# Graph network kernel: the first two node stages unrolled into a software pipeline over units of four blocks

### What is the reference?

```python
# layer 0: agg is the segment maximum of x[dst] by src
x = _layernorm(x + concatenate([x, where(deg > 0, agg, 0)]) @ W.T + b)          # W 128 x 256
# layer 1, message: split by the kernel into two tables per node, made right after layer 0
h = silu(concatenate([x[src], x[dst], edge_attr_50]) @ msg_W1 + msg_b1)         # 306 -> 256
# layer 1, per node; the sum over edges of h is taken first, msg_W2 is applied per node
aggregated = segment_sum(h @ msg_W2 + msg_b2, dst)                              # 256 -> 128
u = silu(concatenate([x, aggregated]) @ upd_W1 + upd_b1)                        # 256 -> 256
x = _layernorm(x + (x + u @ upd_W2 + upd_b2))                                   # 256 -> 128
```

### What was edited?

Both phases are unrolled in Python over the 25 units of four blocks (the last has two) instead of a loop over seven. The engines work on different units in the same step: the table of unit s - 7 (`LAG`) is made in step s, in which unit s gets its sum. Buffers are doubled or more (`xT`, `mx`, `ab`, `uT`, `mT`, `deg`, PSUM banks by role). The layer norm on VectorE, seven instructions with the copy of the rows before and behind them, becomes one statistics instruction for each pair of blocks; the root is taken for a batch of five units at once, and ScalarE normalizes each block in place in `S.x` with a scale and a bias per row. In node0 ScalarE evicts one of the two tables; in node1 VectorE writes the table to `agg`, whose sums have been read, and the DMA takes it from there. The core of the diff (node0; node1 has the same shape):

```diff
-def normalize(v, ph, y, out, s, n):
-    v.tensor_reduce(W.mean[:], y, AX.X, ALU.add).then_inc(s, 1)
-    v.tensor_scalar(W.mean[:], W.mean[:], 1.0 / D, None, ALU.mult).then_inc(s, 1)
-    v.tensor_tensor(y, y, W.mean[:]..., ALU.subtract).then_inc(s, 1)
-    v.tensor_tensor(W.sq[:], y, y, ALU.mult).then_inc(s, 1)
-    v.tensor_reduce(W.var[:], W.sq[:], AX.X, ALU.add).then_inc(W.s_var, 1)
-    v.reciprocal(W.inv[:], W.root[:]).then_inc(s, 1)
-    v.tensor_tensor(out, y, W.inv[:]..., ALU.mult).then_inc(s, 1)
+def pair_stats(v, st, y, b0, n):
+    for p in range(n // 2):
+        last = v.bn_stats(st[:, b0 // 2 + p, :], y[:, 2 * p:2 * p + 2, :].rearrange("p k d -> p d k"))
+    return last
...
+        LAG, BATCH, NXT, NMX = 7, 5, 6, 3
...
-            with pool.Fori(0, NIT) as i:
-                pool.wait_ge(s_T, i)
...
+            for u, (k0, n) in enumerate(UNITS):
+                if u >= NMX:
+                    pool.wait_ge(s_T, turn[u - NMX, "m"] + 1)
+                pool.memset(mx[u % NMX][:], 0.0).then_inc(s_zero, 1)
+                pool.wait_ge(s_zero, u + 1)
+                for k in range(n):
+                    pool.indirect_dma_start(mx[u % NMX][:, k, :], None, S.running[:], ...)
...
 # TensorE
+            for s in range(NU + LAG):
+                if s < NU:
+                    own(s)
+                if s >= LAG:
+                    rows(s - LAG, "n")
+                if s + 1 < NU:
+                    rows(s + 1, "x")
+                    rows(s + 1, "m")
+                if s >= LAG:
+                    tables(s - LAG)
...
 # ScalarE
+            def norm(u):
+                act.wait_ge(s_inv, 2 * (u // BATCH) + 2)
+                for k in range(k0, k0 + n):
+                    last = act.activation(S.x[:, k, :], S.x[:, k, :], ACT.Identity, scale=inv[:, k:k + 1],
+                                          bias=off[:, k:k + 1])
...
 # VectorE
+            for s in range(NU + LAG):
+                if s < NU:
+                    sums(s)
+                    shift(s)
+                    stats(s)
+                for r in range(-(-NU // BATCH)):
+                    if s == batch(r)[1] + 1:
+                        scales(r)
+                if s >= LAG:
+                    second(s - LAG)
...
 # node1, TensorE
+            for s in range(NU + LAG):
+                if s < NU:
+                    hidden(s)
+                if s >= LAG:
+                    rows(s - LAG, "n")
+                if s + 1 < NU:
+                    rows(s + 1, "x")
+                    sums(s + 1)
+                if s < NU:
+                    update(s)
+                if s >= LAG:
+                    table(s - LAG)
```

More of the change, by code:

```diff
@@ L832, in node0_phase, with batch @@
         b1 = ph.sb("b1", [P, 2 * D])
[L833 to L844, removed]
-        block = ph.block()
+        eps = ph.sb("eps", [P, 1])
+        st = ph.sb("st", [P, NBLK // 2, 6])
+        std, inv, off = (ph.sb(n, [P, NBLK]) for n in ("std", "inv", "off"))
+        mx = ph.sbs("mx", NMX, [P, UN, D])
+        xT = ph.sbs("xT", NXT, [P, UN, P])
+        ab = ph.sbs("ab", 2, [P, 2, UN, 2 * D])
+        psT = [ph.bank(f"psT{k}") for k in range(2)]
+        psY = [ph.bank(f"psY{k}") for k in range(2)]
+        psAB = [[ph.bank(f"psA{h}{k}") for k in range(2)] for h in range(2)]
+        names = ("s_w", "s_wT", "s_wc", "s_eps", "s_zero", "s_turn", "s_T", "s_Tc", "s_y", "s_v", "s_st", "s_std",
+                 "s_inv", "s_n", "s_ab", "s_a", "s_b")
+        (s_w, s_wT, s_wc, s_eps, s_zero, s_turn, s_T, s_Tc, s_y, s_v, s_st, s_std,
+         s_inv, s_n, s_ab, s_a, s_b) = (ph.sem(n) for n in names)
+        s_mx, s_out = ph.sems("s_mx", NMX), ph.sems("s_out", 2)
+        block = ph.block()
+        mean = st[:].rearrange("p j (h c) -> p (j h) c", h=2)[:, :, 1]
+        m2 = st[:].rearrange("p j (h c) -> p (j h) c", h=2)[:, :, 2]
+        turn = {(0, "x"): 0, (0, "m"): 1}
+        for s in range(NU + LAG):
+            if s >= LAG:
+                turn[s - LAG, "n"] = len(turn)
+            if s + 1 < NU:
+                turn[s + 1, "x"] = len(turn)
+                turn[s + 1, "m"] = len(turn)
+        order = list(turn)
+        def batch(r):
+            last = min((r + 1) * BATCH, NU) - 1
+            return slice(UNITS[r * BATCH][0], UNITS[last][0] + UNITS[last][1]), last
         @block.sync
@@ L853, in _ @@
             sp.dma_start(b1[:], a.L1_gnn_msg_b1.rearrange("(a d) -> a d", a=1).to_broadcast([P, 2 * D])).then_inc(s_w, 16)
[L854 to L859, removed]
+            for u, (k0, n) in enumerate(UNITS):
+                for q, (made, tab) in enumerate(((s_a, S.tab_a), (s_b, S.tab_b))):
+                    sp.wait_ge(made, u + 1)
+                    sp.dma_start(tab.rearrange("(k p) d -> p k d", p=P)[:, k0:k0 + n, :],
+                                 ab[u % 2][:, q, 0:n, :]).then_inc(s_out[u % 2], 16)
@@ L861, in _ @@
+            for k in range(2):
+                sp.wait_ge(s_out[k], 32 * len(range(k, NU, 2)))
         @block.gpsimd
         def _(pool):
-            pool.memset(ph.ln.eps[:], EPS).then_inc(ph.ln.s_eps, 1)
+            pool.memset(eps[:], EPS).then_inc(s_eps, 1)
             bound = pool.to_reg(P * TE - 1)
-            with pool.Fori(0, NIT) as i:
-                pool.wait_ge(s_T, i)
-                pool.sem_inc(s_turn, 1)
[L868 to L875, removed]
+            for u, (k0, n) in enumerate(UNITS):
+                if u >= NMX:
+                    pool.wait_ge(s_T, turn[u - NMX, "m"] + 1)
+                pool.memset(mx[u % NMX][:], 0.0).then_inc(s_zero, 1)
+                pool.wait_ge(s_zero, u + 1)
+                pool.sem_inc(s_turn, 1)
+                for k in range(n):
+                    pool.indirect_dma_start(mx[u % NMX][:, k, :], None, S.running[:],
+                                            bass.IndirectOffsetOnAxis(ap=S.last[:, k0 + k:k0 + k + 1], axis=0),
+                                            bounds_check=bound, oob_is_err=False).then_inc(s_mx[u % NMX], 16)
@@ L880, in _ @@
             for q in range(2):
-                last = pe.transpose(ps[0][:, q * P:(q + 1) * P], w0[:, q * D:(q + 1) * D], S.ident[:])
+                last = pe.transpose(psY[0][:, q * P:(q + 1) * P], w0[:, q * D:(q + 1) * D], S.ident[:])
             last.then_inc(s_wT, 1)
-            pe.wait_ge(s_wc, 1)
[L884 to L909, removed]
@@ new lines, in rows @@
+            def rows(u, what):
+                q = turn[u, what]
+                k0, n = UNITS[u]
+                wait(pe, s_Tc, q - 1)
+                if what == "n":
+                    pe.wait_ge(s_n, u + 1)
+                if what == "m":
+                    pe.wait_ge(s_mx[u % NMX], 16 * sum(UNITS[w][1] for w in range(u % NMX, u + 1, NMX)))
+                for k in range(n):
+                    t = mx[u % NMX][:, k, :] if what == "m" else S.x[:, k0 + k, :]
+                    last = pe.transpose(psT[q % 2][:, k * P:(k + 1) * P], t, S.ident[:])
+                last.then_inc(s_T, 1)
@@ new lines, in own @@
+            def own(u):
+                n = UNITS[u][1]
+                x, m = turn[u, "x"], turn[u, "m"]
+                pe.wait_ge(s_Tc, m + 1)
+                wait(pe, s_v, 2 * (u - 2) + 1)
+                for k in range(n):
+                    out = psY[u % 2][:, k * D:(k + 1) * D]
+                    pe.matmul(out, xT[x % NXT][:, k, :], w0T[:, 0, :], start=True, stop=False)
+                    last = pe.matmul(out, xT[m % NXT][:, k, :], w0T[:, 1, :], start=False, stop=True)
+                last.then_inc(s_y, 1)
@@ new lines, in tables @@
+            def tables(u):
+                n = UNITS[u][1]
+                q = turn[u, "n"]
+                pe.wait_ge(s_Tc, q + 1)
+                wait(pe, s_a, u)
+                wait(pe, s_b, u)
+                for k in range(n):
+                    for h in range(2):
+                        last = pe.matmul(psAB[h][k // 2][:, k % 2 * 256:(k % 2 + 1) * 256], xT[q % NXT][:, k, :],
+                                         w1[:, h, :], start=True, stop=True)
+                last.then_inc(s_ab, 1)
@@ L911, in _ @@
+            rows(0, "x")
+            rows(0, "m")
+            pe.wait_ge(s_wc, 1)
+            for s in range(NU + LAG):
[8 more added lines that the diff above has]
+                    tables(s - LAG)
         @block.scalar
         def _(act):
[L913 to L924, removed]
@@ new lines, in evict, with roots @@
+            def evict(u, what):
+                q = turn[u, what]
+                n = UNITS[u][1] * P
+                act.wait_ge(s_T, q + 1)
+                if q >= NXT:
+                    w, d = order[q - NXT]
+                    act.wait_ge(s_ab if d == "n" else s_y, w + 1)
+                act.activation(xT[q % NXT][:].rearrange("p k e -> p (k e)")[:, 0:n], psT[q % 2][:, 0:n],
+                               ACT.Copy).then_inc(s_Tc, 1)
+            def roots(r):
+                cols, last = batch(r)
```

(195 more changed lines are left out.)

203 lines of the change are left out of this document (52 added, 151 removed).

### What did one profiled run look like?

How to read it: one execution, slowest core, us unless ns; L and a number is a source line. 1 busy time by engine, 2 the same in 40 slices (tenths; PEclk the granted TensorE clock), 3 DMA queues, 4 the chain that set the end, 5 groups by cost and what they waited for, 6 DMA issues and landing times. The chain is left out here.

```text
span 16561.7 us, 337559 instructions
## 1 busy us (share of the span) xinstructions
PE 11105.2 (67%) x65528; PEld 8873.4 (54%) x65529; DVE 10460.2 (63%) x46809; ACT 5001.4 (30%) x14229; POOL 10342.7 (62%) x14658
## 2 busy tenths in 40 slices
PE   5576667666555555688569999985677776744444
PEld 3466656665333333477458888873454445633333
DVE  9999999998333333488457777662577775433334
ACT  8822222222111111144123333332355553300001
POOL 9988888888555555422235555550477774277775
PEclk9999999999555555599789999997899998755555
DMA  4011111111212111277246666660122223122223
GB/s 158 1 31 32 32 32 32 32 32 34 58 57 57 57 57 56 78 217 217 75 124 182 181 180 181 179 157 10 34 56 56 56 56 37 45 52 52 52 52 56
DMA packets 1919040, 1302.40 MB, mean 79 GB/s; under 512 B 1288636, under 2 KB 1673659, under 8 KB 1918972
## 3 DMA queue, kind: packets, MB, share of 16 engines
q1 hardware_dynamic: 1594684, 599.62, 15.9%
q0 software_dynamic: 324288, 701.98, 15.5%
HBM read 933.68 MB, written 373.78 MB: 79 GB/s over the span
## 5 line engine op out<-in xcount | busy, mean ns | idle before, releaser
L621 POOL DMA_INDIRECT by_src<-send_row,send_pl x1664 | 1615.3, 971 | 1258.3 <-DVE send_row L646 999.5
L962 POOL DMA_INDIRECT edge_fs<-tab_a,edge_ix x1664 | 1573.2, 945 | 1195.9 <-DVE edge_ix L1055 935.1
L1816 POOL DMA_INDIRECT edge_ys<-tab,edge_ix x1664 | 1579.7, 949 | 912.4 <-issue 506.8
L673 PE MATMUL send_psX<-x_res,send_ohT 128*128 x3328 | 1316.4, 499 | 1188.2 <-ACT send_ohT L654 1112.0
L1341 POOL DMA_INDIRECT edge_sv<-tab,edge_ix x1664 | 1616.3, 971 | 556.8 <-issue 437.7
L471 POOL DMA_INDIRECT records<-place_pl,place_place x1568 | 1615.2, 1030 | 399.3 <-issue 399.3
L673 PEld LDWEIGHTS send_psX<-x_res,send_ohT 128*128 128x128 f32 x3328 | 834.8, 312 | 1758.2 <-issue 1758.2
L1860 PE MATMUL edge_psA<-edge_ys,edge_oh 128*128 128x128 f32 x3328 | 861.4, 440 | 1262.5 <-DMA edge_ys<-tab,edge_ix 1243.4
L645 DVE COPY send_row<-send_psX 128x256 f32<-128x256 f32 x832 | 354.3, 426 | 1930.6 <-PE send_psX L673 1930.6
L1860 PEld LDWEIGHTS edge_psA<-edge_ys,edge_oh 128*128 128x128 f32 x3328 | 741.1, 328 | 1382.9 <-issue 1165.7
L1456 PE MATMUL edge_psA<-edge_oh,edge_m 128*128 128x128 f32 x6656 | 939.5, 300 | 594.9 <-DVE edge_m L1437 594.7
(11 more groups left out here) (328 smaller groups left out, 31611.6 us busy)
## 6 DMA issues: line engine op xcount, KB each, us to landing
edge_fd<-tab_b SPq DMA_DIRECT2D x1664, 128.0 KB
max_row<-by_src SPq DMA_DIRECT2D x392, 258.0 KB, 3.9
running<-max_back POOLq DMA_DIRECT2D x392, 256.0 KB
records<-count_tmpl SPq DMA_DIRECT2D x64, 858.0 KB
send_pl<-records SPq DMA_DIRECT2D x832, 66.0 KB, 1.9
edge_pl<-records SPq DMA_DIRECT2D x832, 50.0 KB
place_pl<-in_edge_attr SPq DMA_DIRECT2D x781, 50.0 KB
by_src<-send_row,send_pl POOLq DMA_INDIRECT x1664, 2.4
```

What stands on the lines that cost most here:

```text
L621: pool.indirect_dma_start(S.by_src[:], bass.IndirectOffsetOnAxis(ap=at, axis=0), row[b][:, k, :], None, bounds_check=bound, oob_is_err=Fal ...
L673: last = pe.matmul(psX[b % 2][:, k * P:(k + 1) * P], ohT[b][:, k, :], S.x[:, bass.ds(at, 1), :].rearrange("p a d -> p (a d)"), start=True, ...
L962: pool.indirect_dma_start(rows[b % len(rows)][:, k, :], None, table[:], bass.IndirectOffsetOnAxis(ap=ix[b][:, k:k + 1], axis=0)).then_inc( ...
L1816: pool.indirect_dma_start(ys[b][:, k, :], None, table, bass.IndirectOffsetOnAxis(ap=ix[b][:, k:k + 1], axis=0)).then_inc(s_got[b], 16)
```

### What were the times without the change?

| | before |
|---|---|
| median of 3 runs | 16531.93 us (16516.16 to 16533.18) |
| profiled execution | 16563.28 us, span 16561.7 us |
| mean granted TensorE clock | 0.805 |
| PE busy | 11105.2 us (67%) |
| DVE busy | 10460.2 us (63%) |
| POOL busy | 10342.7 us (62%) |
| ACT busy | 5001.4 us (30%) |

### Did it help?

Faster: a run takes 3.8% less time than it did.

The changed kernel takes 15888.27 us (median of 8 runs, 15872.52 to 15917.46) where the kernel before takes 16521.41 us (median of 8, 16501.08 to 16541.27): a ratio of 0.9621, with a 95% interval of 0.961 to 0.9631, or 633 us less. The forecast was 15900 us.

A forecast was written before the change was run, and what follows sets the result against it. Before, no engine bound either stage, only a chain from engine to engine; after, TensorE should set the pace. Savings of 298 us (node0) + 335 us (node1) = 633 us, and 16532 - 633 = 15899 us; predicted 15900 us, range 15830 to 16050 us.

The forecast's parts named there:

- The step that read the waits: Both node stages: VectorE's waits behind TensorE, 156 us (node0) and 444 us (node1), show an engine-to-engine chain, all on the path.
- TensorE sets the pace, not VectorE: Both node stages after the change: VectorE and ScalarE have less to do per unit than TensorE, giving TensorE 181 and 271 us.
- The clock: Both loops: granted clock rises from 0.70 and 0.72 to nearly full; if it stays near half, about 16320 us.
- The gathers: Node0: 98 gathers with memsets, 150 us in all, slower than TensorE only in the first seven units, adding 24 us.
- The size: Node0's loop falls from 503 to 205 us, node1's from 610 to 275 us: 298 + 335 = 633 us.
- The ways to a slower kernel: Both stages: strongest, TensorE waits each step for ScalarE or table stores at low clock, some 16600 us; slower 0.02.

### Why was the prediction right?

**Main cause.** The kernel became 633 us faster because the two node stages stopped passing each turn from engine to engine. TensorE, which sets the pace once the engines overlap, was idle 263 of 509 us in the first stage's loop and 249 of 624 us in the second's; in the changed kernel it is idle 30 of 212 and 9 of 265 us. This is 472 us of the 656 us in the two loops, and the other 184 us are the same matmuls at a granted clock of 0.93 and 0.95 in place of 0.70 and 0.72. With the new instructions kept but the units done strictly one after the other the kernel was back at 0.996 (0.9944 to 0.9975) of the time before, where the full change has 0.9621. By the two stages themselves, 540 of the 650 us went with the overlap: they took 452.4 and 610.2 us, where they take 239.8 and 283.3 us with it. The other 110 us stay without it, 84 us of them in the first stage, where a shorter wait for the table's eviction (34 us where it was 73) is the largest part. How the new instructions would do in the old turns of seven blocks was not run.

**The step that read the waits was right.** The prediction took VectorE's long waits for TensorE (156 and 444 us) as a sign of a chain, and all of it as lying on the path, because barriers separate the phases. The two stages together became 649.9 us shorter in the profiled runs, and so did the span. With the overlap alone taken out, TensorE's idle time in the two loops rose from 39 to 397 us.

**TensorE sets the pace, not VectorE: right.** With six of the old layer norm's VectorE instructions added for each unit, some 86 us a stage, the stages got 3.7 and 3.2 us longer. With the units one after the other, TensorE's wait for the normalized rows was 14 and 13 us shorter than in the kernel before (118.7 us for 132.4, 118.6 for 131.9). So the statistics instruction, the most visible part of the diff, is a small part of the gain in this order of 25 units.

**The clock: right in direction, rough as a price.** It was expected that the granted clock rises to nearly full once TensorE is dense. In the middle of the loops it is 0.98 and 1.00, and 0.93 and 0.95 over the whole. The Trainium skill says the same in "TensorE: Matmul & The Clock Gate", section "Part 1: The HAM clock gate": the throttled state is the default one, and activity releases it. This case's trace agrees: the clock is 0.70 where TensorE is busy 246 of 509 us and 0.98 where it is busy 119 of 125 us.

The forecast took TensorE's busy time at full clock as its busy time before times the mean clock before: 258 x 0.70 = 181 us and 376 x 0.72 = 271 us. Measured were 182 us, at a clock of 0.93, and 256 us, at 0.95. The first agreement is luck. The 258 us came from a stretch that begins in the phase before and holds 94 instructions that are not the loop's:

```profile
7893.00:7925.00 32.00, 12.28 (x94) 10.31 (x92) 12.76 (x21) 9.01 (x14) 8.89 (x15) 0.75 0.35 116
```

The loop alone gives 246 x 0.70 = 172 us. This is what TensorE took when the gathers were left out (172 us at a clock of 0.98); with them it took 10 us more, because the loop's beginning ran at 0.73. For the second loop the product is 15 us too high, and the loop took 265 us where 275 were forecast. The mean clock is a mean over the stretch, idle time included, and need not be that of the moments in which TensorE works. In that loop before, the matmuls over the edge sums took 0.94 us each on average over 512 and 384 columns (448 in the mean); after the change they took 0.61 us for 512. An estimate from the two: 0.61 x 448 / 512 / 0.94 = 0.57 of the later clock, where the mean of the stretch was 0.72.

**The gathers: right.** The forecast gave GpSimd's gathers of the row maxima 24 us in the first seven units, where no table is made yet. Without them the stage was 20.4 us shorter, half of it waits and half the clock. With tables from the third unit on, and a root for each unit, it was 24.4 us shorter.

**The size.** 298 us were forecast for node0 and 335 for node1; 297.0 and 352.9 us were measured from the last work of the phase before each stage to the first of the phase behind it. That the sum of 633 us is the difference of the medians to the microsecond is luck: the profiled pair differs by 649.9 us. The term that was mis-sized is node1, by 18 us. It was built from 14 equal turns of 43.6 us (610 us), where the loop with its beginning and end took 624 us, and from the clock product above. In node0 two such errors cancel: the loop before was taken 6 us too short (503 for 509 us) and the loop after 7 us too short (205 for 212 us). The latter holds 9 us of the phase before too many, and has no term for the 19 to 20 us in which TensorE waits for ScalarE's evictions, with the gathers (19.1) or without (19.7).

**The ways to a slower kernel** did not come about. TensorE's waits in the changed node0 loop are short (list of waits: us in total, times, longest):

```profile
PE node_psT L878 <- DMA node_mx<-running,last: 9.7, 8, 2.4
PE node_psA L900 <- ACT node_xT L926: 9.3, 8, 1.3
PE node_psY L888 <- ACT node_xT L926: 5.6, 8, 0.8
```

The three together are 25 us of 212. No wait that the lists of the two loops show is for a store of the tables, though stores and gathers together moved 148 GB/s on average in node0's loop and 171 GB/s in its middle, where the loop before moved 61.

What stays open: what the overlap would give at an unchanged clock. The busy time comes back with the order (438 us in the two loops with the overlap, 619 us without it, 621 us in the kernel before), but no run held the clock while it changed the order. The prices of the single new instructions were not taken apart either.

### What carries over to other kernels?

Where a stage between barriers has no engine near fully busy (here TensorE with 246 of 509 and 375 of 624 us) and one engine waits long for another each turn, add up the busy time of the engine with the most of it, within the stage alone: the stage can come near it once units overlap. If that engine is TensorE at a low granted clock, there can be a second gain on top; here the loops fell to 212 and 265 us. Spend the effort on the order and the buffers first; here an order with a distance of two units did as well as one of seven, and fewer instructions on an engine that isn't the pace-setter were worth 4 us out of some 86. In the short stages at both ends of a pipeline look for what overlaps with nothing, such as the gathers of the first units, because a longer distance can make that part longer; here the stage with a distance of seven took 24 us more than the one with two.

### What was not expected of the hardware?

A wait can pay for itself. With the units one after the other, TensorE was made to wait for each table's eviction, 34.3 us in all in the first stage, and the stage got only 3 us longer (452.4 for 449.4 us). Its table matmuls took 129.3 us in place of 157.5 us, with a granted clock, in two units of each run, of 0.71 in place of 0.55, and another wait got 13 us shorter. In the second stage 18.8 us of such waits came with 63 us more busy time, and it got 84 us longer. In these two stages, the price of a wait of a few microseconds could not be read from its length.

The edge phase behind the second node stage, whose code is the same in all kernels, took 2182.1 us before and 2182.2 us changed. In the others it took 2164.5 us (old layer norm added), 2166.1 (no gathers), 2204.1 (one unit after the other), 2217.2 (a distance of two) and 2214.2 (also waiting for the table), in one profiled run each. Its mean granted clock was 0.95 in the two shortest and 0.90 in the three longest (the kernel before and the changed one had 0.94 and 0.92). This spread of 53 us is larger than what three of the experiments changed in the two stages (7, 22 and 26 us). Why the phase got another clock from kernel to kernel was not tried, and the kernels ran on more than one chip. So the stages were compared by their own marks.
